# Eight early shared-expert chunks instead of ten, and router logits built in four strips

**Profiler page.** One profiled execution on the slowest core, in us unless ns is written; L12 is line 12 of the kernel. 1 busy time (PEld: TensorE's weight loads), 2 busy tenths in 40 slices (PEclk: granted clock), 3 DMA queues, 4 the chain that ended last, 5 costly groups with the idle time before them and its releaser, 6 DMA issues. The chain is left out here.

```text
span 1037.4 us, 23434 instructions
## 1 busy us (share of the span) xinstructions
PE 978.7 (94%) x9050; PEld 812.7 (78%) x9050; DVE 763.7 (74%) x1946; ACT 567.0 (55%) x1454; POOL 240.2 (23%) x214
## 2 busy tenths in 40 slices
PE   5988999999999999999999777899999999999996
PEld 4977878887888888788878547878878888888773
DVE  6899999999999999999999963886422222222488
ACT  1698697889779887978897921110002222222000
POOL 2022313212231222222122310476701111111000
PEclk9999999999999999999999988999999999999998
DMA  9752654464565356445634808735269999964686
GB/s 316 284 184 87 235 190 175 173 245 138 179 221 212 139 187 245 160 171 205 232 144 165 265 15 325 271 143 189 67 235 326 365 350 356 359 213 160 228 350 243
DMA packets 91705, 226.86 MB, mean 219 GB/s; under 512 B 12738, under 2 KB 29198, under 8 KB 81098
## 3 DMA queue, kind: packets, MB, share of 16 engines
q1 hardware_dynamic: 83056, 211.66, 56.6%
q0 software_dynamic: 7680, 13.31, 3.4%
q10 hardware_dynamic: 858, 0.40, 0.1%
HBM read 174.81 MB, written 62.65 MB: 229 GB/s over the span
## 5 line engine op out<-in xcount | busy, mean ns | idle before, releaser
L599 ACT ACTIVATE L<-L,cum_s 128x128 f32<-128x128 f32 x1024 | 310.6, 392 | 9.6 <-DMA L<-cum_rows 9.4
L1105 PE MATMUL bank<-xnT,win 128*128 128x131 f32 (+1 forms) x2304 | 274.6, 278 | 1.1 <-DVE cvx L765 1.1
L1105 PEld LDWEIGHTS bank<-xnT,win 128*128 128x128 f32 x2304 | 267.3, 193 | 6.3 <-issue 6.3
L609 ACT ACTIVATE L<-L 128x2048 f32<-128x2048 f32 x64 | 121.8, 1903 | 0.1
L1245 PE MATMUL bank<-wout,y 128*128 128x512 f32 x256 | 117.2, 601 | 1.9 <-DVE y L911 1.9
L759 DVE SCALAR_TENSOR_TENSOR cvx<-bank,hw,cvx 128x128 f32<-128x128 f32 x384 | 112.6, 345 | 5.1
L1918 DVE SCALAR_TENSOR_TENSOR tg<-tg,bank 128x256 f32<-128x256 f32 x32 | 13.5, 421 | 136.5 <-ACT tg L1693 136.5
L793 DVE TENSOR_TENSOR L<-L,cbm 128x2048 f32<-128x2048 f32 x48 | 110.2, 2297 | 2.8 <-ACT L L609 2.8
L515 POOL TENSOR_TENSOR L<-L,cbm 128x2048 f32<-128x2048 f32 x16 | 74.1, 4632 | 99.2 <-ACT L L609 99.2
L1245 PEld LDWEIGHTS bank<-wout,y 128*128 128x128 f32 x256 | 47.7, 192 | 54.8 <-issue 52.5
L1201 PE MATMUL bank<-L,xd 128*32 128x128 f32 x2048 | 81.2, 277 | 0.0
(11 more groups left out here) (251 smaller groups left out, 1564.9 us busy)
## 6 DMA issues: line engine op xcount, KB each, us to landing
L<-cum_rows SPq DMA_DIRECT2D x64, 1024.0 KB, 6.5
made_rows<-zeros SPq DMA_DIRECT2D x16, 1024.0 KB, 6.4
w1s<-in_L_ffn_w SPq DMA_DIRECT2D x32, 512.0 KB, 4.7
w3s<-in_L_ffn_w SPq DMA_DIRECT2D x32, 512.0 KB, 6.7
w2s<-in_L_ffn_w SPq DMA_DIRECT2D x32, 512.0 KB, 7.4
w1s<-made_rows SPq DMA_DIRECT2D x16, 1024.0 KB, 7.1
slot_rows<-zeros SPq DMA_DIRECT2D x16, 520.0 KB, 3.9
win<-slot_rows SPq DMA_DIRECT2D x32, 260.0 KB, 5.6
```

The source lines that it names most:

```text
L599: ins = nc.scalar.activation(row, row, ACT.Relu, scale=-1.0, bias=cum_s[:, n % 2, q * PH + h:q * PH + h + 1])
L609: nc.scalar.activation(L[:, q, :, :], L[:, q, :, :], ACT.Exp, scale=-1.0).then_inc(l_rd[q], 1)
L1105: ins = nc.tensor.matmul(into[:, t * wide:(t + 1) * wide], win[:, k, c0 + t * P:c0 + (t + 1) * P], xnT[:, n % 2, k, HALO - halo:HALO + P], ...
```

**Old kernel.**

| | us |
|---|---|
| median of three runs (1038.67 to 1041.9) | 1040.95 |
| the profiled execution's own time | 1039.78 |
| its span in the trace | 1037.4 |
| TensorE busy | 978.7 (94%) |
| VectorE busy | 763.7 (74%) |
| ScalarE busy | 567.0 (55%) |
| GpSimd busy | 240.2 (23%) |
| TensorE busy from 770 to 955 us, the experts | 184.2 of 185 |
| TensorE busy from 1000 us to the end | 27.7 of 37.4 |
| TensorE idle ahead of the first `up`, put down to the transfer of `sd` | 4.8 |

**Computes.**

```python
x = layernorm(x2)                          # 2048 tokens: 16 chunks of 128
logits = x @ gate_w.T                      # 32 experts
scores = sigmoid(logits)
# top 4 experts of the best 2 of 4 groups, weights normalised, times 2.0
# each expert takes at most 128 tokens:
h = silu(buf @ w1[e]) * (buf @ w3[e]);  ob = h @ w2[e]
shared = silu(x @ shared_gate) * (x @ shared_up) @ shared_down
out = x2 + sum_k weight_k * ob[row_k] + shared
```

**Change tried.** Chunks 8 and 9 go from the early to the late ones, `ORDER` is rearranged, and VectorE gates chunks 8 and 9 ahead of its first pair. `logits` no longer accumulates over the four parts of the hidden width: each part has the router weights (128x32) as stationary operand and writes its own 32 rows of the bank; ScalarE copies a batch's bank to `parts`, and `add_parts` sums the four strips and turns them back with a matmul against `stack`. On TensorE the first batch's logits, with `gate(1)` between them, come ahead of `up(0)`, and `down(4)` ahead of `up(5)`. `su` and `sd` have a semaphore each, and `sd` is loaded after the second batch of rows. The diff, cut:

```diff
-EARLY = 10
-ORDER = [0, 1, 2, 3, 10, 4, 5, 11, 6, 7, 12, 8, 13, 9, 14, 15]
+EARLY = 8
+ORDER = [0, 1, 8, 2, 3, 9, 10, 4, 5, 11, 12, 6, 7, 13, 14, 15]
...
+        parts = w2s[:, NBUF // 2].rearrange("p a f -> p (a f)")[:, 0:BATCH * P]
...
             load_batch(1)
-            sp.dma_start(su[:, :, :], shared_up.rearrange("(p k) f -> p k f", k=KH)).then_inc(sh_ld, 16)
-            sp.dma_start(sd[:, :, :], shared_down.rearrange("(k p) f -> p k f", p=P)).then_inc(sh_ld, 16)
+            sp.dma_start(su[:, :, :], shared_up.rearrange("(p k) f -> p k f", k=KH)).then_inc(su_ld, 16)
             load_batch(2)
+            sp.dma_start(sd[:, :, :], shared_down.rearrange("(k p) f -> p k f", p=P)).then_inc(sd_ld, 16)
...
+            def take_parts(b):
+                on.wait_ge(part_ps, b + 1)
+                on.wait_ge(lg_ps, b)
+                nc.scalar.activation(parts[:, :], bank[6][:, :], ACT.Copy).then_inc(part_rd, 1)
...
+            gated(8)
+            gated(9)
+            combine(0, 1)
             gated(10)
-            combine(0, 1)
+            combine(2, 3)
             gated(11)
-            combine(2, 3)
+            combine(4, 5)
             gated(12)
-            combine(4, 5)
+            combine(6, 7)
             gated(13)
-            combine(6, 7)
+            combine(8, 9)
             gated(14)
-            combine(8, 9)
             combine(10, 11)
             gated(15)
             combine(12, 13)
...
                 for k in range(KH):
-                    ins = nc.tensor.matmul(bank[6][:, j * EXPERTS:(j + 1) * EXPERTS], xnT(c)[:, k, :], gwT[:, k, :],
-                                           start=(k == 0), stop=(k == KH - 1))
+                    ins = nc.tensor.matmul(bank[6][k * EXPERTS:(k + 1) * EXPERTS, j * P:(j + 1) * P], gwT[:, k, :],
+                                           xnT(c)[:, k, :], start=True, stop=True)
                 if j == BATCH - 1:
-                    ins.then_inc(lg_ps, 1)
+                    ins.then_inc(part_ps, 1)
+
+            def add_parts(b):
+
+                on.wait_ge(part_rd, b + 1)
+                wait_set()
+                for j in range(BATCH):
+                    ins = nc.tensor.matmul(bank[6][:, j * EXPERTS:(j + 1) * EXPERTS], parts[:, j * P:(j + 1) * P],
+                                           stack[:, :], start=True, stop=True)
+                ins.then_inc(lg_ps, 1)
...
             def up(c):
-                on.wait_ge(sh_ld, 32)
+                on.wait_ge(su_ld, 16)
                 half(up_bank(c), su, c).then_inc(gu_ps, 1)
...
             turn_xn(2)
             gate(0)
+            turn_xn(3)
             logits(2)
-            turn_xn(3)
-            up(0)
+            gate(1)
             logits(3)
             turn_xn(4)
-            gate(1)
+            add_parts(0)
+            up(0)
             logits(4)
...
             logits(15)
+            down(4)
+            add_parts(3)
             up(5)
-            down(4)
             gate(6)
             count(3)
             up(6)
```

More of the change, by code:

```diff
@@ L1311, in early_turns @@
                     for k in range(KH):
-                        nc.tensor.matmul(bank[6][:, c * EXPERTS:(c + 1) * EXPERTS], early.xnT[:, c, k, :],
-                                         early.gwT()[:, k, :], start=(k == 0), stop=(k == KH - 1))
+                        nc.tensor.matmul(bank[6][k * EXPERTS:(k + 1) * EXPERTS, c * P:(c + 1) * P],
+                                         early.gwT()[:, k, :], early.xnT[:, c, k, :], start=True, stop=True)
             def early_gate():
@@ L1350, in moe_stage @@
         low = sb("low", [P, GROUPS, GROUPS])
+        stack = sb("stack", [P, EXPERTS])
         spare_i = sb("spare_i", [P, 1], I32)
@@ L1440, in got @@
             return w1s[:, 2 * (i % 4):2 * (i % 4) + 2].rearrange("p a k f -> p (a k f)")
-        sh_ld = sem("sh_ld"); dest_rd = sem("dest_rd")
+        su_ld = sem("su_ld"); sd_ld = sem("sd_ld"); dest_rd = sem("dest_rd")
         x_ld = sems("mx_ld", BATCHES); bx_ld = sems("bx_ld", 4); bx_st = sems("bx_st", 4)
@@ L1448, in moe_stage @@
         v_set = sem("v_set"); v_own = sem("mv_own"); g_own = sem("mg_own")
-        xnT_ps = sem("m_xnT_ps"); lg_ps = sem("lg_ps"); cnt_ps = sem("cnt_ps"); g_ps = sem("g_ps"); gu_ps = sem("gu_ps")
+        xnT_ps = sem("m_xnT_ps"); part_ps = sem("part_ps"); part_rd = sem("part_rd"); lg_ps = sem("lg_ps"); cnt_ps = sem("cnt_ps"); g_ps = sem("g_ps"); gu_ps = sem("gu_ps")
         dn_ps = sem("dn_ps"); xeT_ps = sem("xeT_ps"); gue_ps = sem("gue_ps"); dne_ps = sem("dne_ps")
@@ L1531, in _ @@
                 store_early(u)
-                load_base(u + 4)
             def load_slots(e):
@@ L1653, in _ @@
             take_xnT(3)
+            take_parts(0)
+            take_xnT(4)
             tanh_logits(0)
-            take_xnT(4)
             tanh_gate(1)
@@ L1660, in _ @@
             tanh_gate(2)
+            take_parts(1)
+            take_xnT(8)
             tanh_logits(1)
-            take_xnT(8)
             take_xnT(9)
@@ L1666, in _ @@
             take_xnT(11)
+            take_parts(2)
             tanh_logits(2)
@@ L1672, in _ @@
             take_xnT(15)
+            take_parts(3)
             tanh_logits(3)
@@ L1727, in normed @@
                 on.wait_ge(rstd_rd, b)
-                on.wait_ge(v_set, 12)
+                on.wait_ge(v_set, 13)
                 for c in range(BATCH * b, BATCH * b + BATCH):
@@ L1844, in add_down @@
                     .then_inc(pre_rd, 1)
+            nc.vector.tensor_reduce(stack[:, :], ident[:, :].rearrange("p (k e) -> p e k", e=EXPERTS), AX.X, ALU.add)\
+                .then_inc(v_set, 1)
             nc.vector.tensor_copy(tri[:, :], tri_f[:, :]).then_inc(v_set, 1)
@@ L1858, in _ @@
             nc.vector.tensor_copy(rowno[:, :], rowno_i[:, :]).then_inc(v_set, 1)
-            dve.wait_ge(v_set, 17)
+            dve.wait_ge(v_set, 18)
             nc.vector.memset(goes_on[:, :, 0:1], 0.0).then_inc(v_set, 1)
-            dve.wait_ge(v_set, 18)
+            dve.wait_ge(v_set, 19)
             spread_of(1)
@@ L2005, in wait_set @@
             def wait_set():
-                on.wait_ge(v_set, 18)
+                on.wait_ge(v_set, 19)
             def half(bank_no, w, c):
@@ L2026, in up @@
             def up(c):
-                on.wait_ge(sh_ld, 32)
+                on.wait_ge(su_ld, 16)
                 half(up_bank(c), su, c).then_inc(gu_ps, 1)
             def down(c):
+                on.wait_ge(sd_ld, 16)
                 on.wait_ge(h_rd, c + 1)
@@ L2062, in _ @@
             turn_xn(8)
+            add_parts(1)
             up(2)
@@ L2075, in _ @@
             down(2)
+            add_parts(2)
             turn_xn(12)
```

**Predicted.** The experts being unchanged, scatters were to bound the routing stage and TensorE's late chunks the tail: routing's gain of 11 us (7 + 7 - 3) less the tail's 13 gave about +1.5 us, 1042 us, between 1032 and 1051.

**Effect.** Run time went up by 0.52%.

| | before | after |
|---|---|---|
| median of 15 runs, us | 1039.87 | 1044.12 |
| range, us | 1035.73 to 1043.56 | 1042.30 to 1048.09 |
| span of the profiled execution, us | 1037.4 | 1042.6 |

The ratio of after to before is 1.0052, 95% interval 1.0035 to 1.0068: the kernel became slower by about 5.4 us (the medians alone differ by 4.3). The two spans differ by 5.2 us, so the traces can be compared stage by stage. The routing stage begins with the transposes of chunk 2 (`turn_xn(2)`, 625.32 us before, 624.49 after); the table counts from the start of the span.

A forecast was written before the change was run, and what follows sets the result against it.

The forecast's parts named there:

- routing's gain: Stage ahead of the experts: 7 us of slack plus 7 us of earlier scatters less 3 us of restart, 11 us gained.
- the tail's loss: Behind the experts: with eight late chunks at 10.6 us each on TensorE, last addition about 94 us in against 80.5; 13 us lost.
- slack behind the scatters: Entry of the experts: after scatters, landing and slot load they could have begun near 759 us instead of 766.6; about 7 us.
- earlier scatters: Routing, GpSimd: scatters move with the first batch's start, about 6 us, and the last batch may close 1 us; 7 us gained.
- restart: Entry of the experts: TensorE idles some 12 us, then restarts at a low clock, costing about 3 us.
- The experts do not change: Experts stage: TensorE is busy all the time there and the change takes nothing from it.
- What TensorE loses ahead of the experts is worth only the slack of the scatters: Routing: TensorE's shorter queue would allow experts over 25 us earlier, but they need every scatter; about 7 us of slack.
- The first batch starts 6 us earlier: Routing: first logits skip a 4.8 us wait and 6.61 us of up products, but follow gate product, copy, sum; about 6 us.
- The scatters keep that head start and the last batch closes a gap of 1 us: Routing, GpSimd: all scatters move by the first batch's start, about 6 us; the last batch may close a 1 us gap.
- The strips shorten TensorE's queue: Routing, TensorE: saves most of 0.83 us for each chunk's logits, against four times about 0.8 us for adding the strips.
- The strongest way to the other side: Routing: later batches' choices and scatters close their gaps too, experts begin 18 us earlier, time 1036 us; chance of faster 0.28.

**Why the prediction held in its range but was too small in size.**

**Main cause.** The kernel became slower because two chunks of the shared expert went from a place where TensorE's time was nearly free to one where it sets the pace. With everything of the change but that move, the kernel took 0.9969 of the time before (0.9949 to 0.9989); with it, 1.0052 (1.0035 to 1.0068). Ahead of the experts their 21.2 us of products delayed the first expert by 3.2 us; behind them they lengthened the tail from 80.9 to 93.8 us. That is a cost of 9.7 us by the traces and 8.6 by the ratios. The move alone, on the kernel before, gave 1.0048 (1.0024 to 1.0071). TensorE's own work behind the experts is now 8 x 10.58 + 1.72 = 86.4 us without any wait, more than the whole tail of 80.6 us before. The two chunks never moved without the new `ORDER`, so the order's own share is not shown.

**The total.** Forecast were 1042 us, +1.5, with 1032 to 1051 as the range. Measured were 1044.12 against 1039.87 us, a ratio that makes +5.4 us. The sum was routing's gain less the tail's loss, 11 - 13; measured it is 8.0 - 13.2. The 11 were 7 (slack behind the scatters) + 7 (earlier scatters) - 3 (restart); measured they are 8.3 + 2.0 - 2.3, so two small misses took back 2 of the 5 us that the scatters fell short. The range is wide, some 9 us to either side, and slower had no larger chance than no change (0.36 each), so the side was not really called.

**The experts do not change.** Right: 183.4 us from the first expert's gate products to the first late gate product, in both kernels.

**What TensorE loses ahead of the experts is worth only the slack of the scatters.** Right. The prediction put this slack at 7 us and TensorE's wait at 12. In the changed kernel the first expert's transposes started 4.18 us after the last scatter instruction ended (756.14 - 751.96); the kernel before, with 766.41 - 753.92 = 12.49 us there, had 8.3 us of slack. TensorE then waited 14.54 us for the slots.

**The first batch starts 6 us earlier.** Right: its first scatter came 6.1 us earlier, counted from the start of the stage (6.9 from the start of the span).

**The scatters keep that head start and the last batch closes a gap of 1 us.** This step failed, and it is most of the error: the last scatter ended 2.0 us earlier, not 7. From the first scatter to the last, 4.9 us of the head start were lost. The second batch lost 0.7 us: VectorE waited 0.59 us for its tanh, which now comes after the strips' copy and sum. The third lost 1.3: VectorE waited 3.52 us for the up products of chunk 4 instead of 2.28, because these took 6.56 us instead of 5.43 (with `down(4)` put back they took 5.01 in the same place, so this part varies). The last lost 3.3, as VectorE waited 8.10 us for the tanh instead of 4.76, and won 0.4 back afterwards. The prediction took the later batches to run as before, only earlier: it counted the strips' copy and sum on the way to the first batch alone, and it did not read that the new order puts `down(4)`, 3.5 us of chunk 4's shared expert, ahead of the last batch's sum. With `down(4)` put back behind the sum the wait was 5.45 us and the ratio 1.0010 (0.9991 to 1.0028); some 2.7 us of the improvement are that order's, by the trace. With the logits accumulated as before, so with no sum to wait for, the wait was 4.75 us.

**The strips shorten TensorE's queue.** Right, and worth nothing here: a chunk's logits took 0.36 us instead of 0.81 from their start to the next transposes (a saving of 0.45, where the prediction had most of 0.83), but the queue ended 14.54 us ahead of the slots. With the strips taken out the ratio was 1.0035 (1.0012 to 1.0058), not told apart from 1.0052. The Trainium skill, on the page "TensorEngine Tiling (Array Packing)" under "PSUM Bottleneck", warns that after a speedup of TensorE by tiling the copy out of PSUM may become the limit. Here the copy was not the limit: for the last batch it took 0.60 us and ended 2.8 us before the sum began, which stood behind `down(4)`.

**A restart at a low clock costs 3 us.** Nearly right: from the first expert's transposes to its gate products went 6.83 us instead of 4.55, so 2.3. The granted clock averaged 0.57 over this stretch, and 1.00 over the same products before.

**The tail loses 13 us, TensorE's 10.6 us per chunk setting its pace.** Right: 13.2. One chunk took 7.15 + 3.43 us. TensorE was busy for all of the 25.00 us from 975 to 1000 us (22.16 before), and VectorE, which had been busy for 24.00 of those 25 us, dropped to 18.54 and waited for each chunk's products. The 21.2 us do not show in full because TensorE's waits in the tail, 8.7 us before, shrank to 3.5, and because a `down` that had taken 5.37 us behind one of these waits took 3.60; about 1 us is left over. The Trainium skill's page "Perfetto Trace Analysis", under "Optimization Strategy", says that a kernel can have several regimes, between which the most contended engine changes. The trace of the kernel before agrees: from 770 to 955 us, in the experts, VectorE was busy for 43.8 of 185 us, and from 975 to 1000 us for 24.00 of 25.

**The strongest way to the other side, the later batches closing their gaps,** did not come about: the gaps widened.

**What to carry to other kernels.**

Work that fills an engine's wait is cheap where it stands: before moving it, find what the engine will wait for once it is gone. Here 21.2 us taken from TensorE's queue returned 3.2 us, because the scatters were next in line, and cost 12.9 us in the tail, where the queue became the limit. A head start at the first of several batches has to be followed through each later one; a step that adds a hop to a chain (copy, then sum) must not be queued behind unrelated work.

**What the runs showed of the hardware that was not expected.**

A chunk's four matmuls of the program (eight in the trace) with a 128x32 stationary operand and 128 moving columns, each to its own 32 rows of a bank, took 0.36 us from the start of the chunk's logits to the next step, against 0.81 us for four with a 128x128 operand and 32 moving columns: 2.2 times faster for the same products, without the copy and the sum that put the four strips together again. The page "TensorEngine Tiling (Array Packing)" of the Trainium skill, under "Theoretical Speedup", gives up to 4 times for a dimension of 32 or less; 2.2 is what this trace shows.

What a wait costs TensorE afterwards is not fixed by its length. The same `down` products ahead of the first expert, 3.67 us behind a wait of 0.41 in the kernel before, took 6.07 us after 14.54 us of wait in the changed kernel, 4.83 after 14.39 us without the strips, 5.82 after 12.68 with the move alone and 4.97 after 12.09 with `down(4)` put back. The granted clock over the first expert's transposes and these products averaged 1.00 in the kernel before, then 0.57, 0.70, 0.59 and 0.68, so part of each of the last four stretches ran at 1.2 GHz instead of 2.4. The up products of chunk 4 took 6.56 us after a wait of 3.35 in the changed kernel and 5.01 after 3.34 with `down(4)` put back. That 1.6 us made the third batch's scatters come earlier in the second of these kernels, a part of its gain that putting `down(4)` back did not cause. "TensorE: Matmul & The Clock Gate" of the Trainium skill, Part 1, says that the number of slow matmuls at a start varies from run to run; these two times, after equal waits, agree.
